# Four layers over 32 sequences: feed-forward on the raw residual with centred weights, first norm on GpSimd, value products in four groups, small products spread

## The chip, the cores and the metric

The kernel runs on one core of a Trainium2 chip. The metric is device time in microseconds (us), the median of several executions; less is better. The core's engines are named as in the profile: PE (TensorE, matrix products), PEld (its weight loads), DVE (VectorE), ACT (ScalarE), POOL (GpSimd) and SP (SyncE, which here issues every DMA).

## The reference, cut to what matters

A sequence is 256 tokens of 128 channels, and there are 32 of them. Two blocks follow each other, each of a layer norm, an attention with 16 heads of 8 channels, and a feed-forward layer behind a second norm. The first block's attention turns its queries and keys by position (rope); the second has none and scales its products by scalars.

```python
x = L0_attn_a_x                                   # [32, 256, 128]
x = x + _L0_attn_a_ref(_layernorm(x), ...)        # with rope
x = x + _L0_ffn_ref(_layernorm(x), ...)           # W + low-rank part, + b
x = x + _L0_attn_b_ref(_layernorm(x), ...)        # no rope
x = x + _L0_ffn_ref(_layernorm(x), ...)           # the same weights

def _layernorm(x, axis=-1, eps=1e-05):
    m = jnp.mean(x, axis=axis, keepdims=True)
    v = jnp.var(x, axis=axis, keepdims=True)
    return (x - m) / jnp.sqrt(v + eps)
```

## The kernel before, in words

There are 64 passages: 32 sequences through the first block and then, by way of a DRAM tensor `mid`, the same 32 through the second. The program is a pipeline over them. In **turn** c each engine does, for several passages at different stages, one piece of each: passage c has its exponentials and values, c+2 its maxima, c+3 and c+4 its queries and keys, c+5 its first norm, c-1 to c-4 its output, second norm and feed-forward. So 64 turns run with all stages filled, apart from a start and an end. A turn has 16 **slots**, one for each head, and tables at the head of the file (L36 to L44) say in which slot an engine does what besides the head's own work.

In a slot PE makes two matmuls of key-major scores (`ps_st`, L644), then the small products of this slot (`ps_small`), then two matmuls of token-major scores (`ps_mx`, L655), then, where `QUADS_AT` says so, value products (`ps_pv`, L668, 4 matmuls, which are 8 in the trace since each is f32). ACT takes `ps_st` through the exponential (L445). DVE takes the maximum of each `ps_mx` bank (L543); there are two such banks, so PE can be two heads ahead of DVE at most. The maxima go through `mxp` (DVE), a transpose on PE (`mrow`, L693), a copy on ACT (L456) and a DMA (L296) into two extra rows of `qs`, the moving operand of the key-major scores.

Queries and keys are split into three bf16 parts on POOL (L369 to L372), written to DRAM (`parts_dram`, L278) and read back as **stacks** (`qs` by L325, `ks` by three DMAs of L329). The first token-major product of a turn (slot 0) waits for the stacks that were issued in the turn before:

```python
                if h == 0:
                    reach(pe, stacks_in, n, STACKS, 3)
```

SP does its jobs in a fixed order in each turn, `SP_ORDER = ["parts", "rows", "sums", "stacks", "reciprocals"]`, and a wait in one holds all that stand behind it. The job `rows` waits for `mrow_ok`, which ACT raises with its copy of `mrow` in the same turn:

```python
                    if n.has(1):
                        waits += [(mrows_in, 16, 1, 0), (mrow_ok, 1, 2, 0)]
```

The small products share two PSUM banks in turn, in the order of their slots (`ORDER`, L232): a product may start once the one two places ahead of it in that order has been read (`small_bank_free`, L238). Products are named `z` (feed-forward), `xnT` (transpose of the first norm), `mrow`, `qk`, `x1nT` (transpose of the second norm), `y` (output projection) and `v`.

POOL also has a fixed order, `POOL_ORDER` (L45). Its `rstd1` waits for the variance from DVE (`var1`), its `norm` (L381, `ctxn`) makes what PE's `y` multiplies. DVE applies both norms, L563 (`x1n`) and L580 (`xn`), two instructions of 128x128 each per turn.

Of the kernel before, what the change touches and what calls it, by code (L numbers as in the profile page):

```python
# [20 lines left out]
TT = T // 128  # L21
# [14 lines left out]
PE_AT = {"z": 0, "xnT": 1, "mrow": 3, "q": 5, "k": 5, "x1nT": 9, "y0": 12, "y1": 12, "v": 13}  # L36
ACT_AT = {"xnT": 3, "o_sb": 3, "mrow": 3, "x1nT": 9, "v": 13}
DVE_AT = {"var2": 2, "mxp1": 0, "mxp2": 1, "x2": 1, "st1_0": 2, "st1_1": 3, "var1": 4, "x1n_0": 5, "x1n_1": 6,
          "xn_0": 7, "xn_1": 8, "recip": 10, "x1": 12, "st2_0": 14, "st2_1": 15}

QK_OUT_AT = [{(0, 0): 5, (1, 0): 6, (0, 1): 7, (1, 1): 7, (0, 2): 9, (1, 2): 9},
             {(0, 0): 6, (1, 0): 7, (0, 1): 8, (1, 1): 9}]

QUADS_AT = {(0, 0): 6, (0, 1): 7, (1, 0): 9, (1, 1): 10, (2, 0): 14, (2, 1): 17, (3, 0): 18, (3, 1): 19}  # L44
POOL_ORDER = ["splits", "rstd2", "rstd1", "norm", "x1b", "xb", "rope"]  # L45
# [69 lines left out]
def build(nc, io, out):  # L115
# [4 lines left out]
    with ctx:  # L120
# [30 lines left out]
        half_neg = sb("half_neg", [128, TT])  # L151

# [15 lines left out]
        mxp = sb("mxp", [128, TT, 2, H], BF16)  # L168
# [55 lines left out]
        stats2, ve2_ok, rstd2_ok, x1n_ok = sem("stats2"), sem("ve2_ok"), sem("rstd2_ok"), sem("x1n_ok")  # L224
        x1nT_ps, x1nT_ok = sem("x1nT_ps"), sem("x1nT_ok")
# [4 lines left out]
        SMALL = {"z": (-4, x2_ok), "xnT": (4, xnT_ok), "mrow": (1, mrow_ok), "qk": (4, qk_ok),  # L230
                 "x1nT": (-3, x1nT_ok), "y": (-2, x1_ok), "v": (1, v_ok)}
# [15 lines left out]

        N_CONST = 16 * (len(PACKS) - 1)
        N_FIXED = 10
# [97 lines left out]
        def _(pool):  # L347

            fixed = [(half_neg[:, :], -0.5), (vpad[:, :, :, :, :, :], 0.0)]
# [58 lines left out]
            def all_jobs(n):  # L408
                if n.c == FIRST + 1:
                    pool.wait_ge(consts_in, N_CONST)  # L410
                if n.c == 0 and n.i is None:
                    pool.wait_ge(setup_dve, 5)
                for job in POOL_ORDER:
                    step(n, job)
# [3 lines left out]
        def _(act):  # L418
# [18 lines left out]
            def step(n):  # L437
                for h in range(H):
# [37 lines left out]
                    if h == ACT_AT["x1nT"] and n.has(-3):  # L476
                        reach(act, x1nT_ps, n, 1, -2)
                        reach(act, z_ps, n, 1, -3)
                        nc.scalar.activation(x1nT[:, :], small(n, "x1nT")[:, 0:T], ACT.Copy).then_inc(x1nT_ok, 1)
# [13 lines left out]
        def _(dve):  # L493
            def setup():

                dve.wait_ge(consts_in, N_CONST)
                dve.wait_ge(setup_pe, 1)
                nc.vector.tensor_copy(lo1[:, :], ps_pv[0:4, 0, 0:128]).then_inc(setup_dve, 1)
                nc.vector.tensor_copy(ident_bf[:, :], ident)
                for a in range(2):  # L500
# [9 lines left out]
                                               ALU.mult, ALU.add).then_inc(setup_dve, 1)  # L510

# [5 lines left out]
            def variance(stat, mv, ve, n, off, stats_sem, aggr_sem, ve_sem):  # L517
# [4 lines left out]
                reach(dve, aggr_sem, n, 1, off, 1)  # L522
                nc.vector.tensor_scalar(ve[:, :], mv[:, :, 1], LN_EPS, None, ALU.add).then_inc(ve_sem, 1)  # L523
# [4 lines left out]
            def step(n):  # L528
# [3 lines left out]
                for h in range(H):  # L532
# [12 lines left out]
                    if h == DVE_AT["mxp1"] and n.has(1):  # L545

                        reach(dve, mx_ok, n, 16, 2)
                        reach(dve, mrow_ps, n, 1, 1)
                        nc.vector.tensor_copy(mxp[:, :, 0], mx[:, n.ring(1, 2)]).then_inc(mxp1_ok, 1)
                    if h == DVE_AT["mxp2"] and n.has(1):  # L550

                        reach(dve, mxp1_ok, n, 1, 2)
                        nc.vector.tensor_tensor(mxp[:, :, 1], mx[:, n.ring(1, 2)], mxp[:, :, 0], ALU.subtract
# [3 lines left out]
                    for i in range(TT):  # L557
                        if h == DVE_AT[f"x1n_{i}"] and n.has(-3):

                            if i == 0:  # L560
                                reach(dve, rstd2_ok, n, 1, -2)
                                reach(dve, x1nT_ps, n, 1, -3)
                            last = nc.vector.tensor_scalar(x1n[:, i], x1[:, i], mv2[:, i, 0:1], rstd2[:, i:i + 1],  # L563
                                                           ALU.subtract, ALU.mult)
                            if i == 1:
                                last.then_inc(x1n_ok, 1)
# [7 lines left out]
                    for i in range(TT):  # L574
                        if h == DVE_AT[f"xn_{i}"] and n.has(5):

                            if i == 0:
                                reach(dve, rstd1_ok, n, 1, 6)
                                reach(dve, xnT_ps, n, 1, 5)
# [238 lines left out]
```

## Time and profile before

| | |
|---|---|
| median of 3 runs | 1198.41 us (1193.16 to 1204.79) |
| profiled execution, device time | 1188.72 us |
| its span, first to last instruction | 1186.9 us |
| PE busy | 1093.3 us (92%) |
| DVE busy | 1018.6 us (86%) |
| ACT busy | 833.4 us (70%) |
| POOL busy | 640.3 us (54%) |
| DMA, share of 16 engines' span | 43.9% on the queue of the kernel's DMAs |
| mean granted TensorE clock | 0.981 of full speed |

Busy shares are means over the whole span. The page's chain of work that ended last gives 47% of the span to PE, 20% to DVE, 13% to DMA and 7% to SP's queue, so several engines take turns in holding the end, and a change has to be read where it falls within a turn.

### The profile page before, as it was taken

The numbers are of one execution on the slowest core, as the hardware profiler recorded it, in microseconds if no ns is written. First come the engines' busy times: TensorE is split into PE (matmuls) and PEld (weight loads), VectorE is DVE, ScalarE is ACT, GpSimd is POOL, SyncE is SP. The second block draws the span as 40 slices with busy tenths as digits, with TensorE's granted clock in tenths as the row PEclk, the third lists the DMA queues.
The fourth block names the chain that finished last, engine by engine and source line by source line (L and its number), as shares of the span: only waits on it lengthen the run. The fifth ranks groups of instructions, "written<-read, shape, count | busy, mean of one in ns | idle before, by whom it ended". The sixth has DMA issues, their size and how long they took to land.

```text
span 1186.9 us, 30549 instructions
## 1 busy us (share of the span) xinstructions
PE 1093.3 (92%) x9866; PEld 625.7 (53%) x9866; DVE 1018.6 (86%) x2248; ACT 833.4 (70%) x1729; POOL 640.3 (54%) x654
## 2 busy tenths in 40 slices
PE   2699999999999999999999999999999999999894
PEld 1255555555555555555555555555555555555453
DVE  2777898898999999989999999999999999998642
ACT  2266777777787777777777777777777777777571
POOL 6456767767776776776434533443453344344222
PEclk9998999999999999999999999999999999999886
DMA  3434444454454445444444444444454444444311
GB/s 115 123 100 121 137 133 127 134 138 120 129 146 132 128 130 142 124 131 138 139 131 137 139 126 126 133 139 128 129 140 122 128 135 136 129 131 136 96 37 39
DMA packets 141696, 148.55 MB, mean 125 GB/s; under 512 B 23474, under 2 KB 123954, under 8 KB 132274
## 3 DMA queue, kind: packets, MB, share of 16 engines
q1 hardware_dynamic: 141626, 147.65, 43.9%
q8 instruction: 40, 0.66, 0.2%
q14 instruction: 30, 0.25, 0.1%
HBM read 110.92 MB, written 34.60 MB: 123 GB/s over the span
## 4 chain that ended last, share of the span: by engine, by line
PE 47%; DVE 20%; DMA 13%; issue 8%; SPq 7%; POOL 2%; ACT 2%; DVEq 1%; ACTq 0%; POOLq 0%
PE ps_mx L655 12%; PE ps_st L644 11%; PE ps_pv L668 11%; DMA ks<-parts_dram 11%; DVE mx L543 10%; DVE x1n L563 6%; PE ps_small L700 4%; PE ps_small L715 3%; DVE xn L580 3%; SPq L329 2%; PE ps_small L729 1%; SPq L314 1%; PE ps_small L721 1%; SPq L325 1%; PE ps_small L686 1%
## 5 line engine op out<-in xcount | busy, mean ns | idle before, releaser
L543 DVE TENSOR_REDUCE mx<-ps_mx 128x2 f32<-128x512 f32 x1024 | 689.1, 684 | 113.9 <-PE ps_mx L655 104.0
L445 ACT ACTIVATE pt<-ps_st 128x512 f32<-128x512 f32 x1024 | 591.6, 598 | 268.8 <-PE ps_st L644 260.2
L655 PE MATMUL ps_mx<-ks,qs 72*128 72x256 bf16 x2048 | 405.3, 280 | 50.6 <-DMA ks<-parts_dram 27.8
L644 PE MATMUL ps_st<-qs,ks 74*128 74x256 bf16 x2048 | 399.8, 277 | 0.1
L668 PE MATMUL ps_pv<-pt,vpad 128*32 128x256 f32 x4096 | 330.4, 395 | 0.2
L644 PEld LDWEIGHTS ps_st<-qs,ks 74*128 74x128 bf16 x2048 | 158.4, 98 | 229.4 <-ACT pt L445 162.7
L655 PEld LDWEIGHTS ps_mx<-ks,qs 72*128 72x128 bf16 x2048 | 182.8, 99 | 135.8 <-DVE mx L543 75.3
L361 POOL TENSOR_TENSOR rstd<-ve,half_neg 128x2 f32<-128x2 f32 x64 | 44.9, 701 | 295.0 <-DVE ve L523 294.9
L668 PEld LDWEIGHTS ps_pv<-pt,vpad 128*32 128x32 f32 x4096 | 81.2, 108 | 109.2 <-issue 100.8
L563 DVE TENSOR_SCALAR x1n<-x,mv,rstd 128x128 f32<-128x128 f32 x128 | 122.2, 958 | 4.1 <-POOL rstd L361 4.1
L376 POOL TENSOR_TENSOR rstd<-ve,half_neg 128x2 f32<-128x2 f32 x64 | 44.3, 692 | 120.2 <-DVE ve L523 114.8
L369 POOL TENSOR_TENSOR part<-qk,part 128x512 bf16<-128x512 f32 x64 | 74.0, 1157 | 48.9 <-ACT part L430 46.3
L381 POOL TENSOR_TENSOR ctxn<-o_sb,rb 128x512 f32<-128x512 f32 x64 | 81.7, 1276 | 9.4 <-DMA rb<-rsum_dram 9.4
L580 DVE TENSOR_SCALAR xn<-xa,mv,rstd 128x128 f32<-128x128 f32 x128 | 74.5, 584 | 11.0 <-POOL rstd L376 11.0
L372 POOL TENSOR_TENSOR part<-rest,part 128x512 bf16<-128x512 f32 x64 | 74.0, 1157 | 5.0
L370 POOL TENSOR_TENSOR rest<-qk,part 128x512 f32<-128x512 f32 x64 | 74.0, 1157 | 0.0
L400 POOL TENSOR_TENSOR qk_cos<-qk_raw,pack_second 128x512 f32<-128x512 f32 x32 | 42.1, 1314 | 58.3 <-ACT qk_swap L435 58.3
L715 PE MATMUL ps_small<-pack_second,ctxn 128*128 128x128 f32 x512 | 69.3, 279 | 4.1 <-POOL ctxn L381 4.1
L715 PEld LDWEIGHTS ps_small<-pack_second,ctxn 128*128 128x128 f32 x512 | 63.6, 195 | 5.6 <-issue 3.7
L435 ACT ACTIVATE qk_swap<-ps_small,pack_first 64x256 f32<-64x256 f32 x128 | 53.1, 463 | 1.5
L394 POOL TENSOR_TENSOR x1b<-x,pack_rows 128x256 f32<-128x256 f32 x64 | 46.6, 728 | 0.0
L389 POOL TENSOR_TENSOR xb<-xr,pack_rows 128x256 f32<-128x256 f32 x64 | 46.5, 726 | 0.0
(58 smaller groups left out, 1002.5 us busy)
## 6 DMA issues: line engine op xcount, KB each, us to landing
qs<-parts_dram SPq DMA_DIRECT2D x64, 576.0 KB
ks<-parts_dram SPq DMA_DIRECT2D x192, 192.0 KB
parts_dram<-part SPq DMA_DIRECT2D x64, 384.0 KB, 4.8
rb<-rsum_dram SPq DMA_DIRECT2D x128, 128.0 KB
xa<-in_x SPq DMA_DIRECT2D x16, 256.0 KB, 2.8
xr<-in_x SPq DMA_DIRECT2D x16, 256.0 KB, 2.9
mid<-x SPq DMA_DIRECT2D x16, 256.0 KB, 2.3
xa<-mid SPq DMA_DIRECT2D x16, 256.0 KB, 3.0
```

The costliest lines, as they stand in the source:

```text
L369: nc.gpsimd.tensor_tensor(part[:, :, 1], now, part[:, :, 0], ALU.subtract)
L370: nc.gpsimd.tensor_tensor(rest[:, :, :], now, part[:, :, 0], ALU.subtract).then_inc(rest_ok, 1)
L372: nc.gpsimd.tensor_tensor(part[:, :, 2], rest[:, :, :], part[:, :, 1], ALU.subtract).then_inc(parts_ok, 1)
L381: nc.gpsimd.tensor_tensor(ctxn[:, :, :], o_sb[:, n.ring(-2, 2)], rb[:, :, :], ALU.mult).then_inc(norm_ok, 1)
L445: nc.scalar.activation(pt[:, u, h % 4], ps_st[:, ST_BANK[h]], ACT.Exp, scale=float(D) ** -0.5).then_inc(exp_ok, 1)
L543: nc.vector.tensor_reduce(mx[:, n.ring(2, 2), :, h], ps_mx[:, h % 2], AX, ALU.max, negate=True).then_inc(mx_ok, 1)
L563: last = nc.vector.tensor_scalar(x1n[:, i], x1[:, i], mv2[:, i, 0:1], rstd2[:, i:i + 1], ALU.subtract, ALU.mult)
L580: last = nc.vector.tensor_scalar(xn[:, i], xa_now[:, i], mv1[:, i, 0:1], rstd1[:, i:i + 1], ALU.subtract, ALU.mult)
L644: last = mm(ps_st[:, ST_BANK[h], s], ks[0:KALL, r, h, s * 128:s * 128 + 128], qs[0:KALL, r, h, :], start=True, stop=True)
L655: last = mm(ps_mx[:, h % 2, i], qs[0:KMAX, r, h, i * 128:i * 128 + 128], ks[0:KMAX, r, h, :], start=True, stop=True)
L668: last = mm(ps_pv[32 * j:32 * j + 32, r], vpad[:, n.ring(off, 2), s, i, r * 4 + j, :], pt[:, u, j, s], start=(i == 0 and s == 0), stop=(i ...
L715: last = mm(bank[:, i * C:i * C + C], ctxn[:, r, i * 128:i * 128 + 128], woP[a][r], start=(r == 0), stop=(r == 1))
```

## The change

Five edits are made together.

1. **Feed-forward on the raw residual.** In setup the columns of `wfT` are centred (a product with a matrix of 1/128 is subtracted). PE then transposes `x1` itself (`x1T`, in place of `x1nT`), and the second norm's factor `rstd2` is applied where the product is read, in two instructions of 128x128 on DVE (`x2_0`, `x2_1`, a product and a sum with `x1b`). `x1n` is gone. `z` is made in the same turn as `x1T`, one turn earlier than before.
2. **First norm on POOL.** `xn` is two POOL instructions (add of the negated mean, product with `rstd1`), in a new job `x1b_xn` that also makes `x1b` and stands ahead of `norm`. DVE gets a small instruction for the negated mean.
3. **Value products in four groups of 16 records** instead of eight of 8 (`times_v` runs both token halves).
4. **`mxp` is padded with zeros to 128 columns**, so that the `mrow` product fills 128 rows of its bank.
5. **Slots.** The small products stand in other slots: `xnT` 0, `x1T` 1, `mrow` 3, `z` 4, `q` 5, `k` 7, `y` 9 and 11, `v` 13; ACT's copies and DVE's small work move with them.

```diff
-PE_AT = {"z": 0, "xnT": 1, "mrow": 3, "q": 5, "k": 5, "x1nT": 9, "y0": 12, "y1": 12, "v": 13}
-ACT_AT = {"xnT": 3, "o_sb": 3, "mrow": 3, "x1nT": 9, "v": 13}
+PE_AT = {"xnT": 0, "x1T": 1, "mrow": 3, "z": 4, "q": 5, "k": 7, "y0": 9, "y1": 11, "v": 13}
+ACT_AT = {"xnT": 1, "x1T": 2, "o_sb": 3, "mrow": 4, "v": 14}
...
-POOL_ORDER = ["splits", "rstd2", "rstd1", "norm", "x1b", "xb", "rope"]
+POOL_ORDER = ["splits", "rstd2", "rstd1", "x1b_xn", "norm", "xb", "rope"]
...
-        SMALL = {"z": (-4, x2_ok), "xnT": (4, xnT_ok), "mrow": (1, mrow_ok), "qk": (4, qk_ok),
-                 "x1nT": (-3, x1nT_ok), "y": (-2, x1_ok), "v": (1, v_ok)}
+        SMALL = {"z": (-3, x2_ok), "xnT": (4, xnT_ok), "mrow": (1, mrow_ok), "qk": (4, qk_ok),
+                 "x1T": (-3, x1T_ok), "y": (-2, x1_ok), "v": (1, v_ok)}
...
+                if job == "x1b_xn":
+
+                    if n.has(5):
+                        reach(pool, rstd1_ok, n, 1, 6)
+                        reach(pool, xnT_ps, n, 1, 5)
+                    if n.has(-3):
+                        reach(pool, x1_ok, n, 1, -2)
+                        nc.gpsimd.tensor_tensor(x1b[:, :, :], x1[:, :, :],
+                                                bf_rows.unsqueeze(1).broadcast_to((128, TT, C)), ALU.add
+                                                ).then_inc(x1b_ok, 1)
+                    if n.has(5):
+                        xa_now = xa[:, (n.c + 5) // 2 % 2, (n.c + 5) % 2]
+                        for i in range(TT):
+                            last = nc.gpsimd.tensor_scalar(xn[:, i], xa_now[:, i], nm1[:, i:i + 1],
+                                                           rstd1[:, i:i + 1], ALU.add, ALU.mult)
+                        last.then_inc(xn_ok, 1)
...
+                nc.vector.tensor_tensor(wfT, wfT, ps_pv[:, 1, 0:128], ALU.subtract).then_inc(setup_dve, 1)
...
+                if off == 5:
+                    reach(dve, xn_ok, n, 1, 5)
+                    nc.vector.tensor_scalar(nm1[:, :], mv[:, :, 0], -1.0, None, ALU.mult)
...
-                            last = nc.vector.tensor_scalar(x1n[:, i], x1[:, i], mv2[:, i, 0:1], rstd2[:, i:i + 1],
-                                                           ALU.subtract, ALU.mult)
...
-                            last = nc.vector.tensor_scalar(xn[:, i], xa_now[:, i], mv1[:, i, 0:1], rstd1[:, i:i + 1],
-                                                           ALU.subtract, ALU.mult)
...
+                    for i in range(TT):
+                        if h == DVE_AT[f"x2_{i}"] and n.has(-3):
+
+                            if i == 0:
+                                reach(dve, rstd2_ok, n, 1, -2)
+                                reach(dve, x1b_ok, n, 1, -2)
+                                reach(dve, z_ps, n, 1, -2)
...
+                            last = nc.vector.scalar_tensor_tensor(
+                                x2[:, (n.c - 3) // 2 % 2, (n.c - 3) % 2, i], tiles(small(n, "z"))[:, i],
+                                rstd2[:, i:i + 1], x1b[:, i], ALU.mult, ALU.add)
...
+                for s in range(TT):
+                    for j in range(4):
+                        last = mm(ps_pv[32 * j:32 * j + 32, r], vpad[:, n.ring(off, 2), s, i, r * 4 + j, :],
+                                  pt[:, u, j, s], start=(i == 0 and s == 0), stop=(i == 1 and s == 1))
+                last.then_inc(pv_ps, 1)
```

`SP_ORDER` and all DMAs stay as they are.

Three places show what moves. On ACT, from the last value copies of one turn (`vpad`) to the first `qk` copies of the next; `pt` rows are the exponentials, one for each slot. Before:

```order
L487 ACTIVATE vpad<-ps_small 128x2x8x8 x2
L445 ACTIVATE pt<-ps_st 128x512 x6
L450 ACTIVATE xnT<-ps_small 128x256
L456 ACTIVATE mrow<-ps_small 32x256
L461 ACTIVATE o_sb<-ps_pv 128x512
L445 ACTIVATE pt<-ps_st 128x512 x2
```

Now:

```order
L501 ACTIVATE vpad<-ps_small 128x2x8x8 x2
L459 ACTIVATE pt<-ps_st 128x512 x3
L464 ACTIVATE xnT<-ps_small 128x256
L459 ACTIVATE pt<-ps_st 128x512
L493 ACTIVATE x1T<-ps_small 128x256
L459 ACTIVATE pt<-ps_st 128x512
L475 ACTIVATE o_sb<-ps_pv 128x512
L459 ACTIVATE pt<-ps_st 128x512
L470 ACTIVATE mrow<-ps_small 32x256
```

`xnT` and `x1T` stand earlier and apart; `mrow` has moved from ahead of `o_sb` to behind it and behind one more exponential (that of slot 4).

On POOL, one turn of the first block from the split of queries and keys to the first rope product. Before:

```order
L372 TENSOR_TENSOR part<-rest,part 128x2x256
L361 TENSOR_TENSOR rstd<-ve,half_neg 128x2
L376 TENSOR_TENSOR rstd<-ve,half_neg 128x2
L381 TENSOR_TENSOR ctxn<-o_sb,rb 128x512
L394 TENSOR_TENSOR x1b<-x,pack_rows 128x256
L389 TENSOR_TENSOR xb<-xr,pack_rows 128x256
```

Now:

```order
L376 TENSOR_TENSOR part<-rest,part 128x2x256
L365 TENSOR_TENSOR rstd<-ve,half_neg 128x2
L380 TENSOR_TENSOR rstd<-ve,half_neg 128x2
L402 TENSOR_TENSOR x1b<-x,pack_rows 128x256
L408 TENSOR_SCALAR xn<-xa,nm,rstd 128x128 x2
L385 TENSOR_TENSOR ctxn<-o_sb,rb 128x512
L393 TENSOR_TENSOR xb<-xr,pack_rows 128x256
```

Three instructions now stand between the second `rstd` (`rstd1`) and `ctxn`.

On PE, the rows that lead up to `y` (`ctxn`). Before, from the transpose of the second norm in slot 9 to `y` in slot 12:

```order
L707 MATMUL ps_small<-pack_first,x1n 128x128 x2
L655 MATMUL ps_mx<-ks,qs 128x256 x2
L668 MATMUL ps_pv<-pt,vpad 32x256 x4
L644 MATMUL ps_st<-qs,ks 128x256 x2
L655 MATMUL ps_mx<-ks,qs 128x256 x2
L668 MATMUL ps_pv<-pt,vpad 32x256 x4
L644 MATMUL ps_st<-qs,ks 128x256 x2
L655 MATMUL ps_mx<-ks,qs 128x256 x2
L644 MATMUL ps_st<-qs,ks 128x256 x2
L715 MATMUL ps_small<-pack_second,ctxn 128x128 x4
```

Now, from the first value group of the turn in slot 6 to the first half of `y` in slot 9:

```order
L675 MATMUL ps_pv<-pt,vpad 32x256 x8
L651 MATMUL ps_st<-qs,ks 128x256 x2
L705 MATMUL ps_small<-xnT,pack_first 128x256
L662 MATMUL ps_mx<-ks,qs 128x256 x2
L651 MATMUL ps_st<-qs,ks 128x256 x2
L662 MATMUL ps_mx<-ks,qs 128x256 x2
L651 MATMUL ps_st<-qs,ks 128x256 x2
L720 MATMUL ps_small<-pack_second,ctxn 128x128 x2
```

The first half of `y` stands in slot 9, three slots earlier than before, and is the sixth of the seven small products in `ORDER`, two places behind `z`.

## Rows read from the trace of the kernel before

**Rows 1.** Page, part 1: busy us, share of the span, instructions.

```profile
PE 1093.3 (92%) x9866; PEld 625.7 (53%) x9866; DVE 1018.6 (86%) x2248; ACT 833.4 (70%) x1729; POOL 640.3 (54%) x654
```

**Rows 2.** Waits: who waited for whom, us in total, times, longest us.

```profile
PE ps_mx L655 <- DMA ks<-parts_dram: 27.8, 17, 14.4
PEld ps_mx L655 <- DMA ks<-parts_dram: 25.5, 10, 15.2
```

**Rows 3.** Timeline of DVE, once per turn: start us, us, engine, line, operation.

```profile
300.36 0.34 DVE L588 RECIPROCAL rinv<-rs 128x32 f32<-128x32 f32 x1
...
835.91 0.34 DVE L588 RECIPROCAL rinv<-rs 128x32 f32<-128x32 f32 x1
```

**Rows 4.** Chain that ended last, 425 to 462.5 us: start us, us, what.

```profile
426.01 0.39 PE ps_mx L655 x2
...
430.28 0.69 SPq L296
...
436.14 7.14 DMA ks<-parts_dram
...
443.40 0.39 PE ps_mx L655 x2
...
447.69 0.72 SPq L296
...
460.78 0.40 PE ps_mx L655 x2
```

**Rows 5.** Timeline of ACT in that turn: start us, us, line, operation.

```profile
429.11 0.60 ACT L445 ACTIVATE pt<-ps_st 128x512 f32<-128x512 f32 x1 [0.52 <-PE ps_st L644]
429.60 0.38 ACT L450 ACTIVATE xnT<-ps_small 128x256 f32<-128x256 f32 x1
429.86 0.36 ACT L456 ACTIVATE mrow<-ps_small 32x256 bf16<-32x256 f32 x1
430.24 0.60 ACT L461 ACTIVATE o_sb<-ps_pv 128x512 f32<-128x512 f32 x1
```

**Rows 6.** Timeline of PE in that turn, slots 2 and 3.

```profile
427.79 0.38 PE L655 MATMUL ps_mx<-ks,qs 72*128 72x256 bf16 x2
...
428.68 0.39 PE L644 MATMUL ps_st<-qs,ks 74*128 74x256 bf16 x2
```

**Rows 7.** Timeline of PE at the end, value products in groups of 8 and 24.

```profile
1159.97 0.64 PE L668 MATMUL ps_pv<-pt,vpad 128*32 128x256 f32 x8
...
1161.31 1.50 PE L668 MATMUL ps_pv<-pt,vpad 128*32 128x256 f32 x24
```

**Rows 8.** Chain that ended last, 300 to 340 us: small products and one score pair.

```profile
327.97 0.87 PE ps_small L700 x4
...
335.78 0.22 PE ps_st L644 x2
336.00 0.89 PE ps_small L715 x8
```

**Rows 9.** Timeline of DVE in the turn of Rows 4.

```profile
426.44 0.69 DVE L543 TENSOR_REDUCE mx<-ps_mx 128x2 f32<-128x512 f32 x1 [0.20 <-PE ps_mx L655]
...
430.96 0.69 DVE L543 TENSOR_REDUCE mx<-ps_mx 128x2 f32<-128x512 f32 x1
...
432.67 1.43 DVE L563 TENSOR_SCALAR x1n<-x,mv,rstd 128x128 f32<-128x128 f32 x1
```

**Rows 10.** Timeline of POOL in that turn.

```profile
432.09 0.69 POOL L376 TENSOR_TENSOR rstd<-ve,half_neg 128x2 f32<-128x2 f32 x1 [1.48 <-DVE ve L523]
432.75 1.27 POOL L381 TENSOR_TENSOR ctxn<-o_sb,rb 128x512 f32<-128x512 f32 x1
433.98 0.72 POOL L394 TENSOR_TENSOR x1b<-x,pack_rows 128x256 f32<-128x256 f32 x1
```

**Rows 11.** Groups of POOL by shape: line, operation, xcount, busy us, mean ns.

```profile
L354 POOL MEMSET vpad<- 128x64 f32 x8 | 1.3, 158 | 0.5
```

**Rows 12.** Timeline of DVE, 315 to 316 us: one half of the first norm.

```profile
315.80 0.33 DVE L580 TENSOR_SCALAR xn<-xa,mv,rstd 128x128 f32<-128x128 f32 x1
```

More of the change, by code:

```diff
@@ L475, in step @@
                             last.then_inc(qk_ok, 1)
-                    if h == ACT_AT["x1nT"] and n.has(-3):
-                        reach(act, x1nT_ps, n, 1, -2)
+                    if h == ACT_AT["x1T"] and n.has(-3):
+                        reach(act, x1T_ps, n, 1, -2)
                         reach(act, z_ps, n, 1, -3)
-                        nc.scalar.activation(x1nT[:, :], small(n, "x1nT")[:, 0:T], ACT.Copy).then_inc(x1nT_ok, 1)
+                        nc.scalar.activation(x1T[:, :], small(n, "x1T")[:, 0:T], ACT.Copy).then_inc(x1T_ok, 1)
                     if h == ACT_AT["v"] and n.has(1):
@@ L573, in step @@
                         variance(st1, mv1, ve1, n, 5, stats1, aggr1, ve1_ok)
[L574 to L579, printed above, removed]
-                            last = nc.vector.tensor_scalar(xn[:, i], xa_now[:, i], mv1[:, i, 0:1], rstd1[:, i:i + 1],
-                                                           ALU.subtract, ALU.mult)
-                            if i == 1:
-                                last.then_inc(xn_ok, 1)
                     if h == DVE_AT["recip"] and n.has(-1):
@@ L692, in small_product @@
                     for i in pieces:
-                        last = mm(bank[0:2 * H, i * 128:i * 128 + 128], mxp[:, i].rearrange("p a h -> p (a h)"),
-                                  ident_bf[:, :], start=True, stop=True)
+                        last = mm(bank[:, i * 128:i * 128 + 128], mxp[:, i], ident_bf[:, :], start=True, stop=True)
                     done = mrow_ps
@@ L701, in small_product @@
                     done = qk_ps
-                if name == "x1nT":
+                if name == "x1T":
                     if 0 in pieces:
-                        reach(pe, x1n_ok, n, 1, -2)
+                        reach(pe, x1_ok, n, 1, -2)
                     for i in pieces:
-                        last = nc.tensor.transpose(bank[:, i * 128:i * 128 + 128], x1n[:, i], ident)
-                    done = x1nT_ps
+                        last = nc.tensor.transpose(bank[:, i * 128:i * 128 + 128], x1[:, i], ident)
+                    done = x1T_ps
                 if name == "y":
@@ L726, in small_product @@
                     if 0 in pieces:
[L727 removed]
+                        reach(pe, x1T_ok, n, 1, -2)
                     for i in pieces:
[L729 removed]
+                        last = mm(bank[:, i * C:i * C + C], x1T[:, i * 128:i * 128 + 128], wfT,
                                   start=True, stop=True)
@@ L737, in _ @@
                         ("y", (1,), PE_AT["y1"])]
-            small_at += [(name, (0, 1), PE_AT[name]) for name in ("z", "xnT", "mrow", "x1nT", "v")]
+            small_at += [(name, (0, 1), PE_AT[name]) for name in ("z", "xnT", "mrow", "x1T", "v")]
             def step(n):
```

88 lines of the change are left out of this document (36 added, 52 removed).

## The prediction

> **What bounds the kernel now.** The page's shares come first: PE 92%, DVE 86% [rows 1]. They are means, and say only that PE and DVE have little idle time. The list of waits is the second view: PE's token-major products waited 27 times for the landing of the stacks, 53 us in all; the two longest, 14.4 and 15.2 us, are 30 us of that, so some 25 turns began with a short wait for a DMA [rows 2]. The third view is the chain in order of time over two turns in which that happened [rows 4]. Read from slot 0's `ps_mx` pair (call its start M): M at 426.01, SP issues the `mrow` DMA at 430.28, the last stack DMA flies 7.14 us from 436.14, the next M is at 443.40. So it goes round once more: 447.69, 460.78. The two turns take 17.39 and 17.38 us; the mean turn, from 31 reciprocals, takes (835.91 - 300.36)/31 = 17.28 us [rows 3].
>
> This is a loop with a period of one turn: M, then PE and ACT up to the copy of `mrow`, which SP's job `rows` waits for (4.27 and 4.29 us), then SP's issues and the flight of the stacks (13.12 and 13.09 us), then the next M. With nothing else in the way it alone takes 17.4 us. The engines' own work is almost as long, which is why not every turn waits. So two things must get shorter for the turn to get shorter, and either one that gets longer makes it longer.
>
> **The stack loop after the change.** SP's part does not change. What changes is how long after M the `mrow` copy is done. Before, in the rows: the exponential of slot 3 at 429.11, then `xnT` 429.60, then `mrow` 429.86, done 0.36 later, SP 0.06 after that [rows 4, 5].
>
> After, step by step from M = 0. A pair of score matmuls takes 0.22 [rows 8], as does a transposed pair. Slot 0's transpose now stands ahead of M. Slot 1: M's own pair 0.22, `ps_st` 0.22, `x1T` 0.22, second `ps_mx` at 0.66. Slot 2's `ps_mx` at 1.10, but it needs the bank that slot 0's maximum frees; that ends at 426.44 + 0.69 - 426.01 = 1.12 [rows 9], so 1.17. Then a value group. One of 8 records lengthens a slot by 428.68 - 427.79 - 0.22 = 0.67 [rows 6]; 8 more records in the same group add (1.50 - 0.64)/2 = 0.43 [rows 7]; so a group of 16 takes 1.10. Slot 3's `ps_st` starts at 1.17 + 0.22 + 1.10 = 2.49. Its exponential follows 0.43 later (429.11 - 428.68) [rows 5, 6], at 2.92. An exponential keeps ACT for 0.49 (429.60 - 429.11), and `o_sb`, equally 0.60 long, I take the same [rows 5]. So `o_sb` at 3.41, slot 4's exponential at 3.90, `mrow` at 4.39, done at 4.75, SP at 4.81. PE is 0.17 earlier than before at slot 3; ACT loses it again, since `mrow` now stands behind `o_sb` and one more exponential. **The DMA is issued 0.54 us later**, and everything behind it on SP (loads, sums, stacks) with it. The loop: 4.81 + 13.1 = **17.9 us**.
>
> **The PE loop after the change.** `q` takes the bank that `mrow` used, so it waits for the same copy: 4.82. Half of `qk` is 0.43 [rows 8]; slot 5's `ps_mx` at 5.26, its maximum 0.43 later (426.44 - 426.01) at 5.69 [rows 4, 9]. From that maximum to POOL's `rstd1` it was 432.09 - 430.96 = 1.13 [rows 9, 10]; the negated mean adds about 0.1: `rstd1` at 6.92. Then 0.66 to the next POOL instruction, which was `ctxn` and now is `x1b`: 7.58. `x1b` 0.72, two `xn` of X each, `ctxn` 1.27 [rows 10]: ready at 9.57 + 2X, `y` at 9.67 + 2X. PE without a wait would be there at 5.26 + 0.22 + 1.54 + 0.87 + 0.44 + 0.22 = 8.6. What is left of PE's turn: half of `y` 0.45 and a pair 0.22; slot 10 1.54; slot 11 0.89; slot 12 0.44; slot 13 with `v` 0.88; slot 14 1.54; slot 15 0.44; slot 0 up to M 0.44: 6.84 [rows 6 to 8]. The loop: **16.5 + 2X**.
>
> X, a POOL instruction over 128 columns with one tensor read, is in no row. Below, a fill of 64 columns takes 0.16 [rows 11]; above, a sum of two tensors over 256 columns 0.72 [rows 10]. I take 0.45, between the two. The loop is then 17.4 us, 16.8 at the lower end and 17.9 at the upper. So anywhere between the ends the stack loop is the longer, and X sets nothing.
>
> The row of the same work on DVE is 0.33 us [rows 12]. The Trainium skill speaks against the move (GPSIMD Engine Reference, section 4.1, Engine selection): elementwise work belongs on VectorE, GpSimd being about twice as slow with two inputs and near line rate with one. No run here shows this instruction on POOL; by twice the DVE row X would be an estimated 0.66 and the PE loop 17.8, still under the stack loop.
>
> **What costs or gains nothing.** DVE loses four instructions a turn, among them `x1n`, which took up to 1.43 us beside a busy POOL [rows 9], and gets one more piece of `x2` and a small one. PE loses 2 x 0.67 - 1.10 = 0.24 per pair of value groups, 0.96 a turn, and a little at `mrow`. Together 3 us a turn or more, and all of it lies beside the two loops: it turns into waiting at M and at `y`. The wait at `y` holds slot 9's token-major pair and all behind it on PE, for which DVE and ACT wait; it also moves the last `qk` copy later, and with it rope, split and the `parts` DMA, whose margin no row here shows; I price it at nothing, since the loop that it belongs to spans two turns and POOL waits in it.
>
> **The sum.** Some 57 turns run full (an estimate: 64 less a start and an end). In the 25 that waited, +0.54: 13.5 us. In the other 32 the stacks came early by an amount that no row shows, so 0 to 0.54; I take 0.27: 8.6. The start is bound by the same transfers, through a last `qk` copy that comes a slot (about 1.1 us) later, twice: +2. At the end there is no stack loop, and PE's saving counts: some nine pairs of value groups, 2 us, and a last passage without `x1n` and with `z` a turn earlier, about 3: -5 (0 to -10). Sum +19 us. The profiled execution took 1188.72 us (span 1186.9), so 1208, a factor 1.016; on the median of the runs, 1198.41, that is **1217 us**. With the unknowns at their ends it is +8 to +33: 1206 to 1231.
>
> **Rivals.** *The shift is absorbed (no change).* If the stacks queue behind other transfers, a later issue need not land later. Then only the PE loop is longer than before, 17.4 against 17.28: 0.12 x 57 = 7, less 3 for start and end: 1202 us. For it: the flight is still 7 us long after the last issue [rows 4], so data may be moving most of it. Against: the two turns shown kept 13.1 us to 0.03.
>
> *POOL is slower than its bounds (much slower).* From X = 0.71 the PE loop is the longer. DVE's `x1n` shows an instruction of this kind at 1.43 beside POOL's work against 0.33 for `xn` [rows 9, 12]; if POOL is held up in turn, X = 0.8 gives 18.1, 0.82 x 57 = 47 less 3: 1242 us, and X = 1.43 gives 19.4 and about 1315.
>
> *The engines are the bound (faster).* If the landing of the stacks only follows PE, and PE is what counts, its turn is 16 x 0.44 + 4 x 1.10 + 3.3 of small products = 14.7, where it was 15.8 with 8 x 0.67; with the 1.5 us of waits that it has now, 16.2: -1.1 x 57 = -61, start and end -3: 1134 us. It decides if `rows` to landing falls below 16.2 - 4.8 = 11.4 us, or `mrow` is not late. For it: PE's 92% [rows 1], and that more than half of the turns did not wait. Against: both loops above close without PE's sum. The Trainium skill's rule (Perfetto Trace Analysis, section Identifying the Most-Contended Engine) is of this kind: take the engine with the highest occupancy as the bottleneck and work on it first. By that rule this change helps; the trace agrees on which engine it is, not on what a turn waits for.
>
> **How the numbers follow.** Two turns shown close to 0.03 us, and the place of `mrow` on ACT is plain: 0.55 for the forecast. No change by absorption 0.20, a slow POOL 0.13, faster 0.12. The range reaches from 1190 (absorption, with the end's full gain) to 1245 (X = 0.8) and leaves out the faster case and the slowest. About 1% (12 us) can be told from no change here: slower by more is 0.47 of the forecast and the slow POOL, 0.60; within 1% the rest of the forecast and absorption, 0.28; faster 0.12.
>
> **What would show it.** Right: in nearly every turn a short wait of `ps_mx` for `ks`; the `mrow` DMA 4.8 us after M; a wait of `ps_small` (`y`) for `ctxn` of 1 to 2 us in each turn; turns of 17.5 to 17.9; DVE at 75% or less; groups of 16 at 1.1. Wrong: `mrow` issued by 4.3; stacks that fly under 12.6 from `rows` to M; X over 0.7; no wait at `y`.

## The result and the profile after

The changed kernel takes 1257.96 us (median of 4 runs, 1254.08 to 1265.99), the kernel before 1195.79 us beside it (4 runs, 1192.70 to 1204.79): a ratio of 1.0516, 95% interval 1.0434 to 1.0598. It is slower, as forecast, but by 62 us where the sum said 19, and outside the range. The profiled execution took 1265.99 us, with a span of 1264.0 where it was 1186.9.

The page, part 1, which answers to [rows 1], and the view of cores (span, mean granted TensorE clock):

```profile
PE 1070.2 (85%) x9868; PEld 694.9 (55%) x9868; DVE 871.2 (69%) x2121; ACT 822.5 (65%) x1729; POOL 696.7 (55%) x784
...
core 0: 1264.0 us, clock 0.937
```

PE lost 7 points of its share and DVE 17, and the mean granted clock fell from 0.981 to 0.937. The waits (us in total, times, longest us), which answer to [rows 2]:

```profile
PE ps_small L720 <- POOL ctxn L385: 116.5, 59, 3.4
PE ps_mx L662 <- DMA ks<-parts_dram: 17.9, 8, 10.0
```

PE now stands at `y` (L720) for 1.97 us in nearly every turn, and hardly ever waits for the stacks. How long the turns are shows in a table by stretches, each from one M to the next (us; busy us and instructions of PE, PEld, DVE, ACT, POOL; granted clock; DMA share; GB/s):

```profile
353.64:371.25 17.61, 15.26 (x157) 10.27 (x154) 13.53 (x34) 13.16 (x29) 11.79 (x14) 1.00 0.46 137
371.25:388.93 17.68, 15.43 (x157) 10.19 (x154) 14.14 (x34) 13.16 (x29) 13.36 (x15) 1.00 0.43 121
388.93:408.22 19.29, 17.05 (x157) 10.99 (x155) 14.13 (x34) 13.21 (x29) 14.89 (x16) 0.91 0.44 125
408.22:426.00 17.78, 15.29 (x156) 10.25 (x154) 13.49 (x34) 13.16 (x29) 11.77 (x14) 1.00 0.42 120
```

The same 157 matmul records take PE 15.3 us in one turn and 17.05 in another. Most turns have one of two lengths: about 17.7 us at full clock, and 19.3 where the clock was 0.91 in the mean. Of 60 turns read from M to M, 33 kept a clock of 1.00 and took 17.80 us in the mean; the other 27 took 19.75, seven of them 20.6 to 21.7 at 0.76 to 0.84. 17.7 is about what the prediction's sum gives as the mean new turn (17.28 + (13.5 + 8.6)/57 = 17.67). The third of these turns, looked at closely: PE's timeline (slots 6 to 10), and the clock in three stretches of it.

```profile
394.70 0.38 PE L662 MATMUL ps_mx<-ks,qs 72*128 72x256 bf16 x2
395.01 1.07 PE L675 MATMUL ps_pv<-pt,vpad 128*32 128x256 f32 x16
396.01 0.39 PE L651 MATMUL ps_st<-qs,ks 74*128 74x256 bf16 x2
...
397.34 0.38 PE L651 MATMUL ps_st<-qs,ks 74*128 74x256 bf16 x2
399.66 0.68 PE L720 MATMUL ps_small<-pack_second,ctxn 128*128 128x128 f32 x4 [1.94 <-POOL ctxn L385]
...
400.93 1.90 PE L675 MATMUL ps_pv<-pt,vpad 128*32 128x256 f32 x16
```

```profile
397.20:401.00 3.80, 1.86 (x19) 1.30 (x21) 2.10 (x5) 3.68 (x9) 3.00 (x5) 1.00 0.72 198
401.10:404.40 3.30, 3.30 (x24) 1.88 (x17) 1.05 (x3) 1.38 (x3) 2.41 (x2) 0.50 0.57 154
404.50:408.20 3.70, 3.70 (x41) 2.62 (x40) 3.44 (x8) 2.48 (x6) 3.57 (x3) 1.00 0.20 55
```

PE stands 1.94 us at `y` and is busy for 1.86 of 3.80 us; right behind that the granted clock is 0.50, the lower of its two levels (1.2 of 2.4 GHz), and the group of 16 value products takes 1.90 us instead of 1.07. The kernel before has a mean of 1.00 from 240 to 1100 us, with PE busy 824.83 of the 860 us (before, the same view):

```profile
240.00:1100.00 860.00, 824.83 (x7672) 475.89 (x7672) 792.60 (x1735) 644.87 (x1334) 461.84 (x471) 1.00 0.47 132
```

The turn is 19.29 - 17.65 = 1.64 us longer than the mean of the two ahead of it. The clock says the same: 0.09 of 19.29 us is 1.74.

That gives a way to split the loss: (1 - clock) x span is the time lost to the clock, if PE's work was what counted in it (so an upper bound). Before: 0.019 x 1186.9 = 22.6 us, most of it at the start and the end. After: 0.063 x 1264.0 = 79.6, 57 more. The span grew by 77; what is left is 20 us, where the sum was 19. The turns give much the same: 27 of them are 19.75 - 17.80 = 1.95 us longer than those at full clock, 53 us. The closeness of 20 and 19 should not be leaned on: over the other three executions of this kernel the same split leaves 19, 19 and 26, and over those of other kernels it scatters more (see the table below).

### The profile page after: what moved, and what is told of

It reads as the page before. It is cut to its first block, busy times and chain, and to the rows that moved or that the text cites. A ratio compares the mean times of both kernels' runs of the same rounds, so it can differ in the third digit from the quotient of the medians.

```text
span 1264.0 us, 30707 instructions
## 1 busy us (share of the span) xinstructions
PE 1070.2 (85%) x9868; PEld 694.9 (55%) x9868; DVE 871.2 (69%) x2121; ACT 822.5 (65%) x1729; POOL 696.7 (55%) x784
## 4 chain that ended last, share of the span: by engine, by line
PE 36%; issue 23%; POOL 23%; ACT 6%; DVE 5%; DMA 5%; SPq 2%; POOLq 0%; ACTq 0%; DVEq 0%
PE ps_pv L675 11%; PE ps_st L651 8%; PE ps_mx L662 8%; PE ps_small L720 5%; POOL ctxn L385 5%; DMA ks<-parts_dram 3%; POOL xn L408 3%; DVE mx L562 3%; POOL rstd L380 3%; ACT pt L459 2%; POOL rstd L365 2%; PE ps_small L705 2%; POOL part L373 2%; POOL rest L374 2%; PE ps_small L726 1%
## 5 line engine op out<-in xcount | busy, mean ns | idle before, releaser
L675 PE MATMUL ps_pv<-pt,vpad 128*32 128x256 f32 x4096 | 297.5, 411 | 0.7 <-ACT pt L459 0.5
L651 PEld LDWEIGHTS ps_st<-qs,ks 74*128 74x128 bf16 x2048 | 179.0, 99 | 148.9 <-issue 113.2
L662 PEld LDWEIGHTS ps_mx<-ks,qs 72*128 72x128 bf16 x2048 | 193.2, 102 | 90.9 <-DVE mx L562 28.3
L720 PE MATMUL ps_small<-pack_second,ctxn 128*128 128x128 f32 x512 | 99.3, 326 | 120.2 <-POOL ctxn L385 116.5
L675 PEld LDWEIGHTS ps_pv<-pt,vpad 128*32 128x32 f32 x4096 | 111.7, 113 | 107.2 <-issue 57.0
L720 PEld LDWEIGHTS ps_small<-pack_second,ctxn 128*128 128x128 f32 x512 | 82.6, 230 | 138.2 <-DVE x L616 104.6
L447 ACT ACTIVATE qk_raw<-ps_small,pack_first 128x256 f32<-128x256 f32 x64 | 30.2, 472 | 63.9 <-PE ps_small L705 63.9
L444 ACT ACTIVATE qk<-ps_small,pack_first,pack_rows 128x256 f32<-128x256 f32 x64 | 36.7, 574 | 45.0 <-PE ps_small L705 45.0
L408 POOL TENSOR_SCALAR xn<-xa,nm,rstd 128x128 f32<-128x128 f32 x128 | 56.3, 449 | 0.8
L705 PE MATMUL ps_small<-xnT,pack_first 128*128 128x256 f32 x128 | 45.5, 443 | 11.1 <-ACT mrow L470 8.0
```

The lines of the kernel that those rows point to most:

```text
L408: last = nc.gpsimd.tensor_scalar(xn[:, i], xa_now[:, i], nm1[:, i:i + 1], rstd1[:, i:i + 1], ALU.add, ALU.mult)
L651: last = mm(ps_st[:, ST_BANK[h], s], ks[0:KALL, r, h, s * 128:s * 128 + 128], qs[0:KALL, r, h, :], start=True, stop=True)
L662: last = mm(ps_mx[:, h % 2, i], qs[0:KMAX, r, h, i * 128:i * 128 + 128], ks[0:KMAX, r, h, :], start=True, stop=True)
L675: last = mm(ps_pv[32 * j:32 * j + 32, r], vpad[:, n.ring(off, 2), s, i, r * 4 + j, :], pt[:, u, j, s], start=(i == 0 and s == 0), stop=(i ...
L720: last = mm(bank[:, i * C:i * C + C], ctxn[:, r, i * 128:i * 128 + 128], woP[a][r], start=(r == 0), stop=(r == 1))
```

## The experiments

Theory C: the wait at `y`, which the prediction priced at nothing, costs nothing by itself, but makes the granted clock fall again and again. Theory W: the wait is in the loop and costs its length. Theory L: the later `mrow` copy, the stacks or the groups of 16 cost more than the sum said.

**Without the wait.**

```
-PE_AT = {..., "y0": 9, "y1": 11, "v": 13}
+PE_AT = {..., "y0": 12, "y1": 12, "v": 13}
```

> The change with y's two halves back at slot 12 of PE, nothing else. Theory C (the clock): in the turns of the changed kernel that take 19.3 us PE ran part of the time at the lower clock, right behind the wait of about 2 us at y; without that wait the turns are 17.3 to 17.9 and the granted clock stays at 1.00, so 1200 to 1220 us. Theory W (the wait itself is in the loop, clock or no clock): faster too, by what the wait costs a turn. Theory L (the longer turns come from the later mrow copy and the stacks, or from the groups of 16): no change, 1245 to 1265.

Measured 1224.92 us, ratio 1.0302 (1.0220 to 1.0385), 5 us above the range of theory C: theory L falls as the main cause. The clock is 0.971, not yet the 0.981 of before: PE now waits at M, 87.7 us in 62 waits for `ks`, where the changed kernel waited 8 times:

```profile
PE ps_mx L662 <- DMA ks<-parts_dram: 87.7, 62, 9.5
```

In the 45 turns (of 60) in which the clock stayed at 1.00 the turn is 17.73 us in the mean, no shorter than the 17.80 of the change.

**The wait without `y`.** `y` stays at slot 12; PE only waits at slot 9:

```
                        key_major_scores(n, h)
+                   if h == 9 and n.has(-2):
+                       reach(pe, norm_ok, n, 1, -1)
```

> As y12 (y's products at slot 12), but PE still waits at slot 9 for the same ctxn that y waited for. Theories C and W: the place of the products does not matter, the wait does: 1245 to 1265 us, low granted clock in about half of the turns as in the changed kernel. If what hurt was y's place in PE's stream, its bank or the later x1, it is as fast as y12, 1200 to 1220.

Measured 1267.03 us, 1.0637 (1.0543 to 1.0731), clock 0.935, 2 us above the range. The wait brings all of it back, with nothing else of `y` moved:

```profile
PE ps_mx L662 <- POOL ctxn L385: 108.1, 57, 2.3
```

**The wait filled with useless work.** This tells C from W:

```
                        key_major_scores(n, h)
+                   if h == 9 and n.has(2) and n.has(-2):
+                       reach(pe, mx_ok, n, 16, 2, h - 1)
+                       r = n.ring(2, 4)
+                       for _ in range(7):
+                           for i in range(TT):
+                               mm(ps_mx[:, h % 2, i], qs[0:KMAX, r, h, i * 128:i * 128 + 128],
+                                  ks[0:KMAX, r, h, :], start=True, stop=True)
```

> The change, with y where it puts it, and seven more pairs of token-major score products ahead of y at slot 9 (the pair of that slot computed ahead of its time, seven times over, and not signalled; 7 x 0.22 = 1.54 us of work that nobody needs, in the time in which PE stood at y). Theory C: PE has no long gap, the clock holds at 1.00, the loops stay as they are (17.6), so 1205 to 1225 us though PE does 1.5 us more a turn. Theories W and L: y starts no earlier, so no gain: 1255 to 1275.

Measured 1221.30 us, 1.0264 (1.0186 to 1.0342): 1.5 us more work on PE per turn, and 2.5% of before's time, 30 us, less than the change. PE's timeline in one turn, and the windows:

```profile
393.80 0.38 PE L662 MATMUL ps_mx<-ks,qs 72*128 72x256 bf16 x2
...
402.71 1.70 PE L756 MATMUL ps_mx<-ks,qs 72*128 72x256 bf16 x14
404.66 0.71 PE L720 MATMUL ps_small<-pack_second,ctxn 128*128 128x128 f32 x4 [0.25 <-POOL ctxn L385]
...
411.63 0.38 PE L662 MATMUL ps_mx<-ks,qs 72*128 72x256 bf16 x2
```

```profile
240.00:1100.00 860.00, 826.77 (x8129) 557.74 (x8130) 653.36 (x1596) 614.49 (x1295) 500.20 (x563) 1.00 0.46 129
```

The clock is 1.00 in the mean for 860 us. `y` starts no earlier than it did, 404.66 - 393.80 = 10.86 us after M. So the 30 us came back with `y` as late as before, and theory W falls as their cause: the clock cost them. That does not put `y` off the path: from `y` to the next M it is 411.63 - 404.66 = 6.97 us, without a wait for the stacks, so at full clock `y` closes the turn (17.83). Taking that wait away gains nothing more, since then the stacks close a turn of the same length (17.73 in y12).

**Half filled.** `range(3)` in the same place.

> As fill7 with three pairs (0.66 us), so about 1.2 us of the gap at y is left. Theory C: between the changed kernel and fill7, with fewer turns of low clock, 1210 to 1250. Theories W and L: 1255 to 1270, as without it.

Measured 1248.99 us, 1.0479 (1.0392 to 1.0567), clock 0.951:

```profile
PE ps_small L720 <- POOL ctxn L385: 61.0, 58, 3.1
```

1.05 us of wait at `y` per turn are left, and most of the loss: the time is inside theory C's range, but its interval overlaps that of the change.

**`ctxn` ahead of `xn` on POOL.**

```
-POOL_ORDER = ["splits", "rstd2", "rstd1", "x1b_xn", "norm", "xb", "rope"]
+POOL_ORDER = ["splits", "rstd2", "rstd1", "norm", "x1b_xn", "xb", "rope"]
```

> The change with ctxn ahead of x1b and xn on POOL (the job that the change put first goes behind), y at slots 9 and 11. ctxn is then ready 1.6 us earlier after M, but y's bank is still z's, which DVE's two x2 pieces read until after x1b: y can start no earlier than the second x2 piece, which now comes later. Clock theory with that wait: still a wait of 1.5 to 2.5 us at y, now for x2, low granted clock in a third or more of the turns, 1240 to 1265. If xn on POOL ahead of ctxn was the cause of the wait, it is gone: 1200 to 1220.

Measured 1274.97 us, 1.0770 (1.0737 to 1.0803): worse than the change, and 10 us above the range.

```profile
PE ps_small L720 <- DVE x L616: 136.3, 62, 4.5
```

The wait is longer (2.2 us) and has another name. `ctxn` was only the later of two things; the bank that `y` shares with `z` is free only when DVE has read it (`x2`, L616), and that needs POOL's `x1b`.

**The stack loop's term alone, in the kernel before.** In ACT's slot 3, the `o_sb` block stands ahead of the `mrow` block, nothing else.

> The kernel before with one order exchanged on ACT in slot 3: o_sb first, then mrow. The mrow DMA is then 0.60 us later after M, close to the 0.54 of the change, and nothing else is touched. The sum of the prediction: 25 turns x 0.6 and 32 x 0.3 = 25 us more, 1210 to 1225. Rival (absorbed: the landing does not follow the issue): within 5 us of the kernel before.

Measured 1240.88 us, 1.0440 (1.0364 to 1.0517). The `mrow` DMA went out 323.75 - 318.52 = 5.23 us after M, 0.96 later than in [rows 4] and not 0.60, since `o_sb` also waited for its value group; now most turns wait for the stacks:

```profile
318.52 0.39 PE L655 MATMUL ps_mx<-ks,qs 72*128 72x256 bf16 x2 [0.78 <-DMA ks<-parts_dram]
...
322.82 0.60 ACT L455 ACTIVATE o_sb<-ps_pv 128x512 f32<-128x512 f32 x1 [0.34 <-PE ps_pv L668]
323.32 0.36 ACT L460 ACTIVATE mrow<-ps_small 32x256 bf16<-32x256 f32 x1
...
323.75 0.72 SPq L296 DMA_DIRECT2D qs<-mrow  x1
```

```profile
PE ps_mx L655 <- DMA ks<-parts_dram: 59.2, 49, 15.1
```

So a later `mrow` is not absorbed as a whole, though part of it is: where the clock held (54 of 60 turns) the turn is 17.93 us in the mean against 17.26 before, 0.67 more for 0.96. The time is above the range of either theory. Clock 0.963: 23 us of the 49 may be the clock, 26 or more the loop.

**The groups of 16 alone, in the kernel before.** `QUADS_AT = {0: 6, 1: 10, 2: 14, 3: 18}` and the new `times_v`.

> The kernel before with one part of the change alone, value products in 4 groups of 16 (slots 6, 10, 14, 18). Stack loop theory: mrow 0.24 us earlier after M in the turns that wait, PE's 0.96 us a turn turns into waiting: 1175 to 1192. Engine theory (PE's sum sets the turn): 0.96 x 57 = 55 less, about 1137. Clock theory on top: if the gained time becomes gaps of 2 us at M the granted clock falls and it is slower, 1195 to 1215.

Measured 1173.96 us, 0.9887 (0.9812 to 0.9962). PE's busy time falls by 55 us, from 1093.3 to 1037.9; the span falls by 18. The Trainium skill's rule to work first on the engine with the highest occupancy (Perfetto Trace Analysis, section Identifying the Most-Contended Engine) points the right way here if PE's 92% is taken. The same section, though, calls the busy share of matmuls no good measure of how close TensorE is to its limit and names, beside another, the busy share of the weight loads (PEld, 53% [rows 1]), so the prediction's remark that the trace agrees with the rule on the engine goes too far. A third of the work taken off is what came out.

**The stack loop shortened in the changed kernel.** y12, with `mrow` ahead of `o_sb` (`ACT_AT "mrow": 3`):

> y12 (the change with y at slot 12) with the copy of mrow on ACT back in slot 3, ahead of o_sb instead of behind it and one more exponential. In y12 every turn waits for the stacks at M, so the stack loop sets it: the mrow DMA comes 0.86 us earlier after M and the loop with it. Theory: turns of about 17.0 instead of 17.9, 50 us less than y12's 1225, so 1170 to 1195; a little more if the waits at M bring the low clock more often. Rival (the flight of the stacks only starts later, the stacks queue behind other transfers): within 10 us of y12.

Measured 1214.09 us, 1.0197 (1.0120 to 1.0275): 1.05 points less than y12, some 12 us, not 50, between the two ranges, and the intervals overlap. In the second half the loop did shorten: the `mrow` DMA goes out 3.85 us after M (median) where it was 4.82 in y12, and the turn is 16.99 in the mean instead of 17.77. In the first half it goes out 5.96 us after M, later than y12's 5.12, and the turn is 18.57 instead of 18.12. The windows of 240 to 580 us and of 760 to 1100 us, and PE's waits for the stacks in each, in the same order:

```profile
240.00:580.00 340.00, 305.52 (x2796) 198.64 (x2794) 250.58 (x598) 238.05 (x509) 240.39 (x254) 0.91 0.43 122
760.00:1100.00 340.00, 309.42 (x3077) 205.01 (x3075) 263.89 (x659) 244.64 (x520) 166.56 (x200) 0.98 0.48 134
```

```profile
PE ps_mx L662 <- DMA ks<-parts_dram: 23.8, 9, 3.0
PE ps_mx L662 <- DMA ks<-parts_dram: 22.3, 20, 3.1
```

In equal time PE got through 3077 matmuls in the second half (0.98) and 2796 in the first (0.91). PE waits as long in total in both halves, but in 9 waits of 2.6 us in the first and 20 of 1.1 us in the second. Why the waits are longer in the first half shows in a turn of it at full clock:

```profile
529.13 0.39 PE L662 MATMUL ps_mx<-ks,qs 72*128 72x256 bf16 x2
...
532.58 0.37 ACT L470 ACTIVATE mrow<-ps_small 32x256 bf16<-32x256 f32 x1
...
534.46 0.37 SPq L280 DMA_DIRECT2D parts_dram<-part  x1
...
535.06 0.69 SPq L298 DMA_DIRECT2D qs<-mrow  x1
```

`mrow` is copied 3.82 us after M, but its DMA stands behind `parts` on SP and goes out at 5.93. PE then waits 2.41 us for the stacks at the next M, the next turn's clock is 0.82 in the mean, and in that turn the copy itself is late. So it is not the clock alone that took the gain: a queue on SP makes the wait long, and the clock falls behind it.

**Earlier still.** Also `QUADS_AT 3: 19` and `ACT_AT "o_sb": 4`:

> y12_mrow3 with the last value group one slot later on PE (slot 3 instead of 2, behind the mrow product) and o_sb in slot 4 on ACT, so that mrow no longer waits behind the group of 16. Theory: the mrow DMA about 3.4 us after M, the stack loop 16.0 to 16.5, below PE's own turn; the engines set the turn (PE 14.7 and its short waits, 16 to 16.8), 1120 to 1165. Rival (transfers queue): as y12_mrow3 or slower.

Measured 1207.42 us, 1.0154 (1.0081 to 1.0227), far from the range that the loops gave. In the first half `mrow` was copied early and yet sent late (M at 405.39):

```profile
405.39 0.38 PE L662 MATMUL ps_mx<-ks,qs 72*128 72x256 bf16 x2
...
409.13 0.37 ACT L470 ACTIVATE mrow<-ps_small 32x256 bf16<-32x256 f32 x1 [0.97 <-PE ps_small L699]
...
410.92 0.36 SPq L280 DMA_DIRECT2D parts_dram<-part  x1
411.58 0.72 SPq L298 DMA_DIRECT2D qs<-mrow  x1
```

The copy is done at 409.50 and its DMA goes out at 411.58, 6.19 us after M, because SP's queue has `parts` ahead of `rows`, and `parts` waits for POOL's rope and splits. In the changed kernel the two DMAs stand 0.70 us apart in some turns (393.03 and 393.73) and 2.31 in others (356.13 and 358.44), and `mrow`'s goes out right behind its copy: this is the margin that the prediction found in no row, and it was small.

**Filled at M.** y12_early with six pairs of the turn before's scores ahead of slot 0's pair:

> y12_early with six more pairs of score products (of the turn before, 6 x 0.22 = 1.3 us, not signalled and overwritten) ahead of slot 0's token-major pair, where PE waits for the stacks. Clock theory: in the first half, where y12_early's turns take 18.7 at a mean granted clock that falls again and again, the clock holds and turns come down to about 17.5; in the second half, where it held anyway, PE's longer turn costs 0 to 0.4: 1175 to 1195. Rival (the first half is slow for another reason, rope and the parts on SP): 1205 to 1225.

Measured 1236.82 us, 1.0474 (1.0438 to 1.0511), outside what either theory expected. PE no longer waits for the stacks, but its other gap, where `mrow`'s product waits for DVE (40.4 us in 60 waits in y12_early), was not touched, and the clock is 0.969, hardly above 0.961:

```profile
PE ps_small L699 <- DVE mxp L572: 43.7, 62, 1.3
```

That a fill helps only in the gap that the clock falls behind, and is mere work elsewhere, would fit this but is not shown. Why it cost a further 3 points of the ratio was not followed.

**`k` back at slot 5.** y12_early with `"k": 5` and the first half's `qk` copies in their old slots:

> y12_early with k beside q at slot 5 and the qk copies of the first half in the slots that they had before (5 to 9). Theory that the first half hangs on rope: there SP's mrow DMA waits behind the parts DMA, which waits for POOL's rope and splits; the last qk copy one slot earlier moves that by about 1.1 us: first half down from 18.7 to about 17.6 a turn, 1175 to 1190. Rival (only the clock slows the first half): within 10 us of y12_early's 1207.

Measured 1172.58 us, 0.9914 (0.9864 to 0.9963). It is 2 us below the range. It keeps the raw-residual FFN, `xn` on POOL and the groups of 16, and takes 5.7% less time than the change as made, by the two ratios. The clock holds in both halves:

```profile
240.00:580.00 340.00, 305.22 (x3026) 201.46 (x3026) 276.38 (x652) 255.55 (x548) 253.55 (x271) 0.99 0.46 132
760.00:1100.00 340.00, 315.49 (x3146) 208.22 (x3144) 268.50 (x662) 250.53 (x528) 165.22 (x198) 0.99 0.48 136
```

**The same earlier `mrow` in before_pv16.** `QUADS_AT 3: 19`, `o_sb` in slot 4:

> before_pv16 (value products in groups of 16, nothing else of the change) with the last group one slot later on PE and o_sb in slot 4 on ACT, so that mrow is ahead of both. Stack loop theory: mrow about 0.6 to 0.9 us earlier after M; in the second half the turn falls from 17.0 to about 16.4, in the first half by less since rope stands behind: 1140 to 1165. Clock theory: if PE then stands still for more than it does now, some turns fall to the lower clock and it is 1165 to 1190.

Measured 1218.90 us, 1.0307 (1.0285 to 1.0330), 4% above before_pv16 and above both ranges. Ahead of the value group, the `mrow` product meets a bank that is still being read:

```profile
PE ps_small L692 <- DVE x L612: 42.0, 58, 1.5
```

Again a short wait on PE that an expectation had not seen, and a clock of 0.948 in the profiled execution (0.962 to 0.966 in the other three).

**All by the clock.** Spans and clocks of the profiled executions; "clock" is (1 - clock) x span less the 22.6 of before, "rest" is what it leaves of the difference in span (us):

| kernel | span | granted clock | span less before | clock | rest |
|---|---|---|---|---|---|
| the change | 1264.0 | 0.937 | +77 | 57 | +20 |
| y12_wait9 | 1267.7 | 0.935 | +81 | 60 | +21 |
| fill3 | 1260.0 | 0.951 | +73 | 39 | +34 |
| y12 | 1219.3 | 0.971 | +32 | 13 | +20 |
| fill7 | 1215.8 | 0.975 | +29 | 8 | +21 |
| norm_first | 1277.1 | 0.944 | +90 | 49 | +41 |
| before_mrow_late | 1235.6 | 0.963 | +49 | 23 | +26 |
| y12_mrow3 | 1210.3 | 0.941 | +23 | 49 | -25 |
| y12_early | 1205.7 | 0.961 | +19 | 24 | -6 |
| y12_early_fill6 | 1233.4 | 0.969 | +47 | 16 | +31 |
| y12_early_k5 | 1164.6 | 0.979 | -22 | 2 | -24 |
| before_pv16 | 1168.6 | 0.977 | -18 | 4 | -23 |
| before_pv16_early | 1221.4 | 0.948 | +35 | 41 | -6 |

The change, y12_wait9, y12 and fill7, which differ in the wait and what fills it, have clocks from 0.935 to 0.975 and leave 20 or 21 us here; fill3, which differs in the same way, leaves 34. That four agree so well is partly luck: over the other executions of each kernel the rest is 19 to 26 for the change, 6 to 26 for y12_wait9, 16 to 18 for y12, 18 to 37 for fill3 and 25 to 42 for fill7. So the split is good to some 20 us, enough to tell the main share from the rest and no more. The direct measure is fill7 against the change: 30 of the 62 us come back with nothing but PE's gap filled. y12_mrow3 leaves 45 less than y12, but its `mrow` DMA was earlier in the second half alone, where the turns are 0.78 us shorter, some 25 us in 32 turns; the other 20 are more than its loops show, as an upper bound on the clock allows.

## Why the prediction was right and wrong

**The stack loop: its delay right, its length not.** The `mrow` DMA goes out 4.80 us after M, where 4.81 was worked out (timelines of PE and SP, one turn):

```profile
353.64 0.38 PE L662 MATMUL ps_mx<-ks,qs 72*128 72x256 bf16 x2
...
358.44 0.70 SPq L298 DMA_DIRECT2D qs<-mrow  x1
...
364.31 0.68 PE L720 MATMUL ps_small<-pack_second,ctxn 128*128 128x128 f32 x4 [1.89 <-POOL ctxn L385]
...
371.25 0.38 PE L662 MATMUL ps_mx<-ks,qs 72*128 72x256 bf16 x2
```

But PE reaches the next M at 371.25 and finds the stacks there: from the `mrow` DMA to M it is 12.81 us without a wait, where the prediction carried 13.1 over. So the stack loop is not the longer one in this turn. The reading of [rows 2] was also high: most of PEld's 10 waits are PE's own at the same M, so some 19 turns waited in the kernel before and not 25, which takes about 2 us off the sum. And the lower end of the range should be 13.5 + 2 - 10 = +5.5, not +8.

**POOL's instruction: right.** X was taken as 0.45, from two rows far off:

```profile
L408 POOL TENSOR_SCALAR xn<-xa,nm,rstd 128x128 f32<-128x128 f32 x128 | 56.3, 449 | 0.8
```

It is 0.449 us, 1.36 times DVE's 0.33 [rows 12], so the rival of a slow POOL, which began at 0.71, is out. That 0.45 was met so closely is partly luck, since it was only a value between two distant rows. The factor of two that the prediction tried as well is, in its own words, for two inputs, and `xn` reads one tensor.

**The PE loop: right in its terms, wrong in its rank.** `y` at 9.67 + 2X = 10.57 after M; in the turn above it began at 364.31, 10.67 after M, and M follows 6.94 later, where 6.84 was worked out. The wait of 1 to 2 us is there, 1.97 in the mean. The loop is 17.61 in that turn and 17.6 to 17.8 in most turns at full clock, not 17.4, and it is the one that closes the turn. The prediction had it as the shorter and wrote that X sets nothing; the two loops came out equal within 0.1 us or so (17.73 for the stacks in y12), so the forecast lost little by it.

**The small terms: right.** DVE's share is 69%, under 75. A group of 16 lengthens its slot from 394.70 to 396.01, less a pair of 0.22: 1.09, where 1.10 was taken.

**The sign that failed:** a short wait for `ks` in nearly every turn. There are 8, in turns at full clock too, since the wait at `y` brings PE to M later than the stacks; with that wait away (y12), PE waits for them 62 times. The rival of absorption as a whole is refuted by before_mrow_late (0.67 of 0.96 us came through), that of the engines as the bound by before_pv16, which gave 18 us where PE's sum had 55.

**The step that failed** is under *What costs or gains nothing*: PE's saved time "turns into waiting at M and at `y`", and the wait at `y`, "I price it at nothing". At full clock that price is right, though not for the reason given: the loop with `y` is not covered, it closes the turn, but without the wait the turn is as long (17.73 in y12 against 17.80). What it left out is that PE's own speed depends on what PE did just before. The groups of 16 took a us of work a turn from PE, and `y` at slot 9 put the free time in one piece. The time then came back as half-speed matmuls: 53 us by the turns of the profiled execution, at most 57 of its 77 by the split, and by the medians 30 of 62, which fill7 gives back. One number of before pointed at the risk: with PE 92% busy the mean granted clock was 0.981, so next to nothing was lost to it, and there was something to lose. The Trainium skill says that the loop nest decides whether matmuls stay at full clock (TensorE: Matmul & The Clock Gate, section Loop structure matters more than you think). The traces here agree, with 0.937 against 0.975 for the same loops with a hole and without.

**The direction was right for a smaller reason** than the real one. Without the fall of the clock the time would have lain in the range: fill7, whose clock holds through the full turns, is at 1.0264, where the forecast was a factor 1.016. Its loss of 31 us is still more than the 19 of the sum: the turns at full clock are 17.80 in the mean and not 17.67, and the rest was not followed.

**Open:** why a wait of the same 1.9 us is followed by the lower clock in one turn and not in the two before it; and why fill7 still loses 31 us where the sum had 19. No run varied the place of a gap while keeping its length.

## What to carry to other kernels

A wait on TensorE that another loop hides is not free: price it once as hidden, and once with the turn's matmuls partly at half speed, and compare the granted clock before anything else when a result is off. (1 - clock) x span, kernel against kernel, splits the two roughly, here to some 20 us. When work is taken off the busiest engine of an in-order pipeline, decide where its idle time will go; here the same parts were 5% slower or 0.9% faster by where a few products and copies stood.

## What the runs showed that was not expected

The changed kernel became 30 us faster by computing 1.5 us of useless products in each turn (fill7). At the lower level a group of 16 value products took 1.90 us instead of 1.07. Three attempts to shorten the stack loop (y12_mrow3, y12_early, before_pv16_early) lengthened a wait of PE or made a new one, and all three had a lower clock (0.941, 0.961, 0.948) than the kernels with the later `mrow` (y12 0.971, before_pv16 0.977).
